# A three-layer cross network on one core: 3x10 tiles with x held in PSUM, VectorE transposes, an accumulator set per phase kind, and granules of six tiles in three-slot rings

### What is the reference?

```python
def _L0_rec_ref(x, W0, W1, W2, b0, b1, b2):     # x: (512, 39, 32), gathered from 39 tables
    hidden, finals = x, []
    for i in range(3):
        z = jnp.einsum('bmd,bnd->bmnd', x, hidden).reshape(B, -1, D)
        cur = jax.nn.relu(jnp.einsum('bcd,co->bod', z, Ws[i]) + bs[i][None, :, None])   # o: 200
        if i != 2:
            hidden, direct = cur[:, :100, :], cur[:, 100:, :]
        else:
            direct = hidden = cur
        finals.append(direct)
    return jnp.sum(jnp.concatenate(finals, axis=1), axis=-1)                             # (512, 400)
h = jnp.concatenate([z, dense_ctx], axis=1)
h = jnp.maximum(h @ W_top1 + b_top1, 0.0)
h = jnp.maximum(h @ W_top2 + b_top2, 0.0)
y = h @ W_top3
```

### What does the change do?

The tiles of A and C become three x by ten hidden positions for each partition group: thirty tiles of 128 rows and one of 60 rows (and the bias) instead of 32 of up to 125 rows. A granule is six tiles; each phase ends with a granule of one tile. All three rings have three slots. In A and C, x is copied to PSUM once for a phase, and hidden is read from SBUF. The transposes of x and of hidden go from TensorE to VectorE, as 32x32 blocks, and the stores to DRAM put the blocks in their place. Each of the kinds A, B and C has its own accumulators. VectorE, ScalarE, GpSimd and SyncE run unrolled code. The weights of the head are loaded earlier.

```diff
-MG, NGRP = 5, 25
-TG = 4
-ZF_SLOTS, ZH_SLOTS, ZL_SLOTS = 3, 4, 3
-HR_SLOTS = 2
-ZL_LAG = 3
-DVE_LOW = {1, 6, 11, 15}
+NC, J, G = 10, 3, 10
+EX = J * 2 * G
+LT = J * G + 1
+TILES = T0 + 2 * LT
+TG = 6
+PAIRS = G // 2
+QB, QA = 2, PAIRS + 1
+OFFSETS = QB + 2 * QA
+SLOTS = 3
+HR_SLOTS = 4
+DVE_LOW = {0, 5, 10}
+LOW_LAG = 2
+LOW_AT = {"C": 3, "B": 4, "A": 10}
+SUM_AT = {"C": 4, "B": 5, "A": 11}
+TAKE_AT = {"B": 6, "A": 12}
+POOL_AT = {"C": 4, "B": 6, "A": 12}
...
+def granule_tiles(kind, q):
+    if kind == "B":
+        return min(T0, TG * q + TG) - TG * q
+    return 2 * J if q < PAIRS else 1
...
+            def high_part(kind, i, q):                                  # ScalarE
+                key = kind, i, q
+                n0, s = Z[key], slot_of(*key)
+                act.wait_ge(z_done, n0)
+                if n0 > SLOTS:
+                    act.wait_ge(pe_used, n0 - SLOTS)
+                n, k = granule_tiles(kind, q), rows_of(kind, q)
+                act.activation(zh[0:k, s, 0:n, :], zf[0:k, s, 0:n, :], ACT.Copy).then_inc(zh_done, 1)
...
+                act.activation(xps[:, 2 * bank:2 * bank + 2, :], xb[:, s, 2 * bank:2 * bank + 2, :], ACT.Copy
+                               ).then_inc(x_spread, 1)
...
+                dve.tensor_tensor(zf[:, s, :, :].rearrange("p (g j) c -> p g j c", g=2),
+                                  xps[:, 0:J, :].unsqueeze(1).to_broadcast([P, 2, J, COLS]),
+                                  hr[:, k % HR_SLOTS, :, :].unsqueeze(2).to_broadcast([P, 2, J, COLS]),
                                   ALU.mult).then_inc(z_done, 1)
...
+            def low_part(kind, i, q):                                   # GpSimd has the same
+                key = kind, i, q
+                n0, s = Z[key], slot_of(*key)
+                dve.wait_ge(zh_done, n0)
+                if n0 > SLOTS:
+                    dve.wait_ge(pe_used, n0 - SLOTS)
...
+            def turn_hidden(kind, i):
...
+                dve.transpose(hidden_t[:, :, :, :].rearrange("p e n c -> p (e n c)"),
+                              taken[:, :, :].rearrange("p e n -> p (e n)")).then_inc(hidden_turned, 1)
+            turn_x(0)
+            for i in range(-1, BLOCKS + 2):
+                for o in range(OFFSETS):
+                    lk, lq, ldi = before(o)
+                    if (lk, i + ldi, lq) in LOWD:
+                        low_part(lk, i + ldi, lq)
+                    for kind, di in (("C", -1), ("B", 0), ("A", 0)):
+                        if o == SUM_AT[kind]:
+                            add_halves(kind, i + di)
+                        if o == POOL_AT[kind]:
+                            turn_hidden(kind, i + di)
+                            pool_direct(kind, i + di)
+                    if (i, o) in TURNS:
+                        turn_x(TURNS[i, o])
+                    kind, q = kind_at(o)
+                    if exists(kind, i):
+                        product(kind, i, q)
...
-                for e in range(DB):
-                    last = pe.matmul(hid_ps[0:HALF, e * P:(e + 1) * P], taken[:, "BA".index(kind), e, :], ident[:, :],
-                                     start=True, stop=True, is_transpose=True)
-                last.then_inc(hidden_done, 1)
```

More of the change, by code:

```diff
@@ L7 @@
 BLOCKS = CHUNKS * D // DB
[L8 to L12 removed]
+PER_CHUNK = BLOCKS // CHUNKS
 SHIFTS = (F + 1) // 2
@@ L82, in build_counts @@
                 hidden[kind, i] = len(hidden) + 1
[L83 to L86, removed]
+            if kind != "B" and q < PAIRS:
+                pair[kind, i, q] = len(pair)
+            if q == 0:
+                for bank in {"B": (0,), "A": (1, 0), "C": (0, 1)}[kind]:
+                    spread[kind, i, bank] = len(spread) + 1
         for kind, di in (("C", -1), ("B", 0), ("A", 0)):
@@ L126, in count, with run_steps @@
             const = f(self.rep) - slope * self.rep
-            if self.fused:
-                shifts.append(BLOCKS + len(shifts))
-                return (self.expr + shifts[-1]) * slope + (const - slope * shifts[-1])
             return self.expr * slope + const
-    def run_steps(engine, step, first, unroll, begin=-2, end=BLOCKS - 2, last=BLOCKS + 1):
+    def run_steps(engine, step, first, unroll, begin, end, last):
         for i in range(begin, first):
@@ L140, in run_steps @@
             for k in range(unroll):
-                step(Step(first + k, turn * unroll + (first + k), engine is nc.sync))
+                step(Step(first + k, turn * unroll + (first + k)))
         for i in range(end, last + 1):
@@ L166, in build @@
+        hidden_t = sb("hidden_transposed", [P, DB, 4, 32])
         pooled = sb("pooled", [P, CHUNKS, 2 * UNITS])
         ident = sb("ident", [P, P])
[L168 to L174, removed]
@@ new lines, in build @@
+        xt = sb("x_transposed", [P, SUB_D, FP // 32, 32])
+        idx = sb("idx", [P, CHUNKS, F], i32)
+        x2_dram = nc.dram_tensor("x_transposed_dram", [2 * F, BLOCKS, COLS], f32, kind="Internal").ap()
+        hidden_dram = {k: nc.dram_tensor(f"hidden_dram_{k}", [BLOCKS, P, COLS], f32, kind="Internal").ap()
+                       for k in "AB"}
+        acc = {k: ctx.enter_context(nc.psum_tensor(f"acc_{k}", [P, DB, 512], f32)) for k in "ABC"}
+        xps = ctx.enter_context(nc.psum_tensor("x_spread", [P, J + 1, COLS], f32))
@@ new lines, in build @@
+        zf_flat = zf[:, :, :, :].rearrange("p a j c -> p (a j c)")
+        xb_flat = xb[:, :, :, :].rearrange("p a j c -> p (a j c)")
+        hr_flat = hr[:, :, :, :].rearrange("p a j c -> p (a j c)")
+        xs_flat = xs[:, :, :].rearrange("p a c -> p (a c)")
+        xg_flat = xg[:, :, :].rearrange("p a c -> p (a c)")
+        GW = W_CHUNK * UNITS
+        stage = [v.rearrange("p (t o) -> p t o", o=UNITS)
+                 for v in (zf_flat[:, 0:GW], zf_flat[:, GW:2 * GW], xb_flat[:, 0:GW], hr_flat[:, 0:GW])]
@@ new lines, in build @@
+        w0_stage = [v.rearrange("p (t o) -> p t o", o=UNITS)
+                    for v in (zf_flat[:, 2 * GW:2 * GW + T0 * UNITS], xs_flat[:, 0:T0 * UNITS])]
+        w1t = xg_flat[0:KTOP, 0:4 * 512].rearrange("p (k n) -> p k n", k=4)
+        w2t = xs_flat[:, 0:1024].rearrange("p (k n) -> p k n", k=4)
+        w3t = xs_flat[:, 1024:1026]
+        b1t = xs_flat[:, 1026:1030]
+        b2t = xs_flat[:, 1030:1032]
+        ht = hr_flat[0:KTOP, 0:2048].rearrange("p (k n) -> p k n", k=4)
+        h1 = zf_flat[:, 0:2048].rearrange("p (k n) -> p k n", k=4)
@@ L224, in build @@
         a3_loaded = sem("a3_loaded")
[L225 to L231, removed]
+        xb_loaded = {k: sem(f"xb_loaded_{k}") for k in "AC"}
+        x_spread = sem("x_spread_done")
+        hr_loaded = [sem(f"hr_loaded{s}") for s in range(HR_SLOTS)]
+        hx_loaded = sem("hx_loaded")
         z_done = sem("z_done")
@@ L263, in tiles_of, with before, slot_of, store_hidden_rows @@
                          K0LAST if t == T0 - 1 else K0) for t in range(TG * q, min(T0, TG * q + TG))]
[L264 to L295, removed]
-            pool.dma_start(parts_dram[bass.ds(n * SUB_BLOCKS, SUB_BLOCKS), :, :].rearrange("k b n -> b k n"),
-                           p3[:, :, :]).then_inc(parts_stored, 16)
+            base = T0 + (LT if kind == "C" else 0)
+            if q == PAIRS:
+                return [(0, base + J * G, EX + 1, EX)]
+            return [(u, base + 2 * J * q + u, P, P) for u in range(2 * J)]
+        def before(o):
+            return kind_at((o - LOW_LAG) % OFFSETS) + ((o - LOW_LAG) // OFFSETS,)
+        def slot_of(kind, i, q):
+            return (Z[kind, i, q] - 1) % SLOTS
+        def store_hidden_rows(dst, at):
+            return [bass.AP(dst.tensor, dst[at:at + 1, 0:1, 32 * pb:32 * pb + 1].offset,
+                            [[COLS, 32], [P, DB], [32 * COLS, 4], [1, 32]]) for pb in range(4)]
         block = ctx.enter_context(nc.Block())
@@ new lines, in _, with store_x @@
+            for n in range(W_CHUNKS):
+                if n >= 4:
+                    sp.wait_ge(w_high, 1 + n - 3)
+                    sp.wait_ge(w_low, 1 + n - 3)
+                t0, t1 = W_CHUNK * n, min(2 * LT, W_CHUNK * n + W_CHUNK)
+                sp.dma_start(stage[n % 4][:, 0:t1 - t0, :], w12[:, t0:t1, :]).then_inc(stage_loaded[n % 4], 16)
+            sp.dma_start(ident[:, :], identity_in).then_inc(const_loaded, 16)
+            def store_x(n):
+                sp.wait_ge(x_turned, n + 1)
+                for pb in range(4):
+                    for fb, rows in ((0, 32), (1, F - 32)):
+                        for v in range(2):
+                            r = F * v + 32 * fb
+                            at = x2_dram[r:r + 1, SUB_BLOCKS * n:SUB_BLOCKS * n + 1, 32 * pb:32 * pb + 1].offset
+                            dst = bass.AP(x2_dram.tensor, at, [[BLOCKS * COLS, rows], [P, SUB_D], [1, 32]])
+                            sp.dma_start(dst, xt[32 * pb:32 * pb + rows, :, fb, :]).then_inc(x_stored, 16)
@@ new lines, in repeat_x @@
+            def repeat_x(kind, i):
+                if not exists(kind, i):
```

(210 more changed lines are left out.)

531 lines of the change are left out of this document (164 added, 367 removed).

### What did one profiled run look like?

One profiled execution on the slowest core, in us unless ns is written; L12 is line 12 of the kernel. 1 busy time (PEld: TensorE's weight loads), 2 busy tenths in 40 slices (PEclk: granted clock), 3 DMA queues, 4 the chain that ended last, 5 costly groups with the idle time before them and its releaser, 6 DMA issues.

```text
span 2961.4 us, 57892 instructions
## 1 busy us (share of the span) xinstructions
PE 2765.9 (93%) x18564; PEld 2719.8 (92%) x18564; DVE 1944.1 (66%) x1999; ACT 1525.7 (52%) x2005; POOL 2397.3 (81%) x1091
## 2 busy tenths in 40 slices
PE   0599999999999999999999999999999999999998
PEld 0599999999999999999999999999999999999996
DVE  3466666676666666666676666666676666676662
ACT  2355555555555555555555555555555555555552
POOL 6488888888888888888878888888888888888882
PEclk9899999999999999999999999999999999999999
DMA  4423223233222223233223223222323322322211
GB/s 126 106 76 82 74 74 83 62 84 87 80 74 81 77 68 83 63 85 87 83 69 85 79 66 82 76 72 76 89 73 88 80 76 72 89 79 75 73 39 28
DMA packets 244354, 229.43 MB, mean 77 GB/s; under 512 B 28550, under 2 KB 242166, under 8 KB 244051
## 3 DMA queue, kind: packets, MB, share of 16 engines
q1 hardware_dynamic: 238047, 222.49, 26.9%
q0 software_dynamic: 6112, 5.18, 1.0%
HBM read 206.82 MB, written 20.78 MB: 77 GB/s over the span
## 4 chain that ended last, share of the span: by engine, by line
PE 74%; POOL 12%; issue 6%; DVE 4%; ACT 2%; DMA 1%; DVEq 0%; SPq 0%; POOLq 0%; ACTq 0%
PE acc L844 49%; PE acc L846 23%; POOL z_low L462 10%; DVE z_low L717 4%; POOL x_gathered L442 3%; ACT z_high L533 1%; PE hid_ps L794 1%; PE acc L875 0%; DMA x_repeated<-w_top 0%; DVE z_full L704 0%; PE spread L880 0%; DMA x_three_times<-x_transposed_dram 0%; PE hid_ps L813 0%; DMA hidden_dram_B<-hidden_transposed 0%; DVEq L753 0%
## 5 line engine op out<-in xcount | busy, mean ns | idle before, releaser
L844 PE MATMUL acc<-weights,z_high 125*128 125x400 f32 (+3 forms) x9088 | 2715.2, 367 | 110.8 <-POOL z_low L462 72.4
L462 POOL TENSOR_TENSOR z_low<-z_full,z_high 125x1024 fp32r<-125x1024 f32 (+1 forms) x896 | 2192.3, 2472 | 474.7 <-PE acc L846 403.8
L846 PE MATMUL acc<-weights,z_low 125*128 125x200 f32 (+2 forms) x9088 | 2322.5, 256 | 0.0
L533 ACT ACTIVATE z_high<-z_full 125x1024 fp32r<-125x1024 f32 (+2 forms) x1152 | 1208.4, 1049 | 1284.0 <-PE acc L846 886.6
L844 PEld LDWEIGHTS acc<-weights,z_high 125*128 125x128 f32 (+3 forms) x9088 | 1712.9, 188 | 135.0 <-DVE z_low L717 47.1
L704 DVE TENSOR_TENSOR z_full<-x_repeated,spread 125x1024 f32<-125x1024 f32 x1024 | 1243.9, 1220 | 781.2 <-POOL z_low L462 758.3
L846 PEld LDWEIGHTS acc<-weights,z_low 125*128 125x128 f32 (+2 forms) x9088 | 1744.4, 192 | 0.0
L717 DVE TENSOR_TENSOR z_low<-z_full,z_high 125x1024 fp32r<-125x1024 f32 (+1 forms) x256 | 360.4, 1408 | 18.6 <-PE acc L846 11.7
L442 POOL DMA_INDIRECT x_gathered<-tbl,idx x156 | 176.5, 1132 | 36.1 <-issue 30.5
L695 DVE TENSOR_TENSOR z_full<-x_shifted,spread 118x1024 f32<-118x1024 f32 (+1 forms) x128 | 138.2, 1087 | 78.5 <-POOL z_low L462 47.9
L580 ACT ACTIVATE spread<-hidden_repeated 125x512 f32<-125x512 f32 x256 | 149.4, 584 | 23.7 <-issue 14.4
(11 more groups left out here) (42 smaller groups left out, 154.0 us busy)
## 6 DMA issues: line engine op xcount, KB each, us to landing
x_repeated<-x_transposed_dram SPq DMA_DIRECT2D x320, 200.0 KB
x_shifted<-x_transposed_dram SPq DMA_DIRECT2D x192, 273.0 KB
hidden_repeated<-hidden_dram_B SPq DMA_DIRECT2D x640, 50.0 KB
hidden_repeated<-hidden_dram_A SPq DMA_DIRECT2D x640, 50.0 KB
x_three_times<-x_transposed_dram SPq DMA_DIRECT2D x192, 39.0 KB
hidden_dram_B<-hidden_transposed SPq DMA_DIRECT2D x64, 100.0 KB
hidden_dram_A<-hidden_transposed SPq DMA_DIRECT2D x64, 100.0 KB
x_transposed_dram<-x_transposed SPq DMA_DIRECT2D x128, 39.0 KB
```

The source lines that it names most:

```text
L462: pool.tensor_tensor(zl[0:k, slot_of % ZL_SLOTS, 0:n, :], zf[0:k, slot_of % ZF_SLOTS, 0:n, :], zh[0:k, slot_of % ZH_SLOTS, 0:n, :].bitcast ...
L533: act.activation(zh[0:k, (n0 - 1) % ZH_SLOTS, 0:n, :], zf[0:k, (n0 - 1) % ZF_SLOTS, 0:n, :], ACT.Copy).then_inc(zh_done, 1)
L844: pe.matmul(phase[:, e, 0:2 * UNITS], high, weights[0:k_high, w, :], start=(q == 0 and u == 0), stop=False)
L846: last = pe.matmul(phase[:, e, UNITS:2 * UNITS], low, weights[0:k_low, w, 0:UNITS], start=False, stop=(last_q and u == len(tiles) - 1))
```

### What were the times without the change?

| | before |
|---|---|
| median of 3 runs | 2964.09 us (2962.33 to 2964.25) |
| the profiled execution | 2962.96 us, its span 2961.4 us |
| PE / PEld | 2765.9 us (93%) / 2719.8 us (92%) |
| GpSimd | 2397.3 us (81%) |
| VectorE / ScalarE | 1944.1 us (66%) / 1525.7 us (52%) |
| mean granted TensorE clock | 0.994 |
| DMA | 229.43 MB, 244354 packets |
| chain that ended last | PE 74%, GpSimd 12%, issue 6%, VectorE 4% |

### What was predicted before the run?

TensorE was taken to bound the kernel: 2588 us of pairs, 288 of ring waits and about 133 of start and end gave 3009, less some 10: forecast 3000 us, 8 in 10 between 2890 and 3070, slower 0.61.

### Faster or slower?

New time over old: 1.0481, so slower.

The kernel is slower: 3104.79 us (3101.51 to 3108.72) against 2963.21 us, a ratio of 1.0481 (95% interval 1.0467 to 1.0495). The forecast was 3000 us, at most 3070.

The account below looks back on a forecast made before the run.

Parts of the forecast that it names:

- the one that the prediction named: Rounding and subtraction in three-slot rings: a one-tile granule leaves too little TensorE work to hide them; 288 us in all.
- matmuls (2588 us): On TensorE: the 8,832 pairs of matmuls left after the change take 2588 us.
- ring waits (288): TensorE's waits for granules in the three-slot rings: 4.5 us a block, 288 us in all.
- start and end (133, less 10): Start and end of the kernel: about 133 us, less some 10 for earlier head weights and a start with fewer weights.
- 35 us of transposes: Transposes of x that leave TensorE: some 35 us by estimate, together with those of hidden.
- the first granule of A: TensorE there: a chain of 10.8 us under 8.2 us of its work, so a wait of 2.6 us.
- the first of C: TensorE at C's first granule: 5.3 us of work against 4.1 us there, so a wait of 1.2 us.
- runs of GpSimd granules: Successive granules subtracted by GpSimd, 3.7 us each against TensorE's 3.5, add 0.7 us of waits a block.
- the rounding: ScalarE's rounding of a six-tile granule, scaled by 1.5 from four tiles: 1.5 us.
- What the change takes off TensorE: On TensorE: two of 71 tiles a block, 75 us, and the transposes, all on the path: 110 us to be had.
- The way to the other side: Rival: three-slot ring waits are absorbed as small ones were before, leaving the full 110 us gain, 2852 us; faster 0.33.

### Why was the prediction right in its direction and wrong in its size?

The main cause of the outcome is that TensorE waits where it did not wait before, and that its clock falls after some of these waits. It waits in nearly every block, because granules of one tile take a whole slot of three-slot rings, and at every sixth block, because its loop has become too long to be held and each jump back stalls it. With one-tile granules in buffers of their own the time fell from 3104.79 to 3000.20 us; with TensorE's program written out, without a loop, it fell to 3055.34; with both to 2969.89, 0.2% above the kernel before. So the larger cause is the one that the prediction named. What put the forecast of 3000 us, at most 3070, too low is the rest of its sum.

- *The step that failed: the sum itself.* The forecast added up matmuls (2588 us), ring waits (288) and start and end (133, less 10). It had no term for jumps on TensorE, and none for blocks that something disturbs. The jumps cost 49 us: so much came back with TensorE's program written out. In that run the mean of the 61 full blocks was 45.31 us where 44.94 had been counted, 24 us over 64 blocks, and start and end, as what 64 such blocks leave of the time, came to 155.5 us and not 123, another 32. Together these are the 105 us by which the forecast fell short. The sum could have been tried on the kernel before: 9,088 pairs, 35 us of transposes and 133 us give 2831 us, 132 less than it took. There the mean block was 43.9 us against 42.2 undisturbed, and start and end by the same count some 153 us.
- *The jump back.* The description of the change names unrolled code for VectorE, ScalarE, GpSimd and SyncE; the sum did not look at TensorE's own loop, which went from two blocks to six. Its nine jumps back cost 49 us (5.5 us each), and 30 us once the one-tile granules were apart. One of them is about 3.3 us of idle time, then 7 us at half the clock. A loop of three blocks, with ten more jumps, cost another 61 us. The Trainium skill's page "Runtime: NRT & Kernel Launch" (Instruction fetch mechanics) says that a taken branch to code outside the two-page window forces a fetch before execution can go on, and gives TensorE's store as 2048 instructions. The trace agrees that such a jump waits for code: 16 KB packets of instructions number 142 without a loop, 167 with nine jumps and 187 with nineteen. It bears out neither size: two blocks are at least 1,136 instructions, more than two such packets hold by the page's 256 instructions each, and ran with 19 packets and no wait on "issue"; three blocks are 1,656 matmuls and weight loads, some 1,700 instructions by estimate (142 packets for 64 blocks), and were loaded anew.
- *Ring waits after a one-tile granule.* The mechanism was right, the waits too large. 2.6 us were forecast at the first granule of A, 1.2 at the first of C and 0.7 over runs of GpSimd granules, 4.5 in all. The trace shows 1.6, 0.9, and none: the chain before A took 10.1 us under 8.5 of TensorE's work, not 10.8 under 8.2, and GpSimd's subtraction took 3.5 us, not 3.7, so it keeps up with TensorE's 3.5. (Scaled from four tiles to six, the rounding would have been 1.6 us and not the 1.5 of the sum; it measured 1.5.) An undisturbed block took 44.0 us, 3.6 above the 40.4 us of its pairs: 2.5 are idle time, and the rest is mostly pairs that follow more slowly around the one-tile granules. With VectorE made to multiply for A before it subtracts for B, the wait at the first granule of A went away but came back at two other granules, and the kernel took 3182.39 us: the order is not a cause that can be removed by itself.
- *The clock after a ring wait.* Missing from the sum. With no jumps left, the mean granted clock was still 0.979 against 0.994 before. In 27 of 61 blocks it fell to half after such waits, and a block without gathers then took 45.7 us instead of 44.2, which is about 0.7 us over the mean block if each cost as much. With the one-tile granules apart as well it stayed at 1.00 from 200 to 2800 us. The 3.6 to 3.8 us by which an undisturbed block exceeds its pairs and this 0.7 come near the 4.5 us forecast, but that is luck, as the forecast had no such term.
- *The gathers.* Also missing from the sum. In blocks where GpSimd gathers the next chunk of x, its gather of 0.96 us can come between two subtractions of 3.5 us that TensorE waits for: 45.2 us instead of 44.2 at full clock in the run without a loop. This is no cause of the loss, since the kernel before lost more in such blocks (45.3 us in most of them, against 42.2).
- *What the change takes off TensorE.* The count was right: two of 71 tiles and the transposes were priced at 110 us over 64 blocks, 1.7 us a block (42.2 us before against 69 tiles of two pairs at 0.293 us, 40.4 us). But TensorE's busy time in an undisturbed block fell only from 42.2 to 41.5 us, so no run gave the whole 110 us.
- *The way to the other side.* The rival that the rings would absorb the waits, 2852 us, did not come: even with the one-tile granules apart and no loop the kernel took 2969.89 us. TensorE still waits there for 111.6 us for GpSimd in A between 200 and 2800 us, about 77 of them at A's first granule, which came at least in part from the single extra buffer of that run.

### What carries over to other kernels?

A ring of three slots gives a stage two granules of the consumer's time to hide in; count that time at the smallest granules, not at the average one, and give odd small pieces buffers of their own. When an engine's loop is unrolled further, count its instructions: see in the profile whether instruction packets grow with the passes, and price a jump, and a wait, as the idle time plus the clock that may fall after it. Before you trust a sum of steps, work it out for the kernel before: what it lacks there, it lacks in the forecast.

### What did the runs show of the hardware?

- A loop of two blocks on TensorE (1,136 matmuls and weight loads beside a few transposes and waits) ran with 19 instruction packets in the whole run and no wait on "issue" at a granule. Loops of three and six blocks were loaded anew on each pass (187 and 167 packets against 142 for code with no loop), at 5.5 to 6.1 us a jump, and 3.4 to 4.0 us where the ring waits were smaller. Code without jumps was loaded with no wait on "issue".
- With no jumps but waits of 1.7 us at A and 1.0 us at C in each block, TensorE's granted clock fell to half (1.2 GHz) in 27 of 61 blocks; with 1.3 us at A and little at C (the one-tile granules apart) it stayed at 1.00 from 200 to 2800 us.
- GpSimd's subtraction took 2.48 us for 1,024 elements a partition and 3.51 us for 1,536, less than in proportion.
